# A two-pass graph layer pair: loads issued two steps sooner, x issued by SP alone, and 28 second-pass loads multiplied inside the first pass

## The chip, the cores and the metric

The kernel runs on one core of a Trainium2 chip. The metric is the device time of one execution in microseconds (us). The engines are named PE (matmul; PEld is its weight load), DVE, ACT, POOL and SP; SP and ACT issue all DMAs here.

## The reference

```
x1  = layernorm(x + 0.9 * (adj @ x) + 0.1 * h)          # adj 8192 x 8192, x and h 8192 x 128, float32
A   = adj + I;  d = rowsum(A) ** -0.5                   # layer 2
x2  = layernorm(x1 + (d[:,None] * A * d[None,:] @ x1) @ W.T + b)
```

Both layers multiply the same matrix, adj (268 MB), from the left. Layer 2 needs x1, scaled by d and multiplied by W: the kernel calls that product u, so that layer 2 is adj @ u plus small terms. A block of u is known only when layer 1 has finished those rows.

## The kernel before

The matrix is cut into 16 row blocks of 512 rows (numbered 0 to 15) and 8 column groups of 1024 columns. One **load** is one row block by one group, 2.1 MB, in four quadrants; SP issues two of them and ACT two. A load is used up in four **steps** of 256 columns each.

**What a step costs.** DVE turns the step's tile (32x32 transposes, in place, or for every third to fifth step into PSUM; lines 843 and 845). ACT rounds it to the fast float32 format (`a_hi`, line 711). POOL (line 485), or DVE where the tile went to PSUM (line 850), subtracts to get the rest (`a_lo`). PE multiplies: hi with the high and the low part of the other factor, lo with the high part, two column tiles each, so 6 matmuls of 512 columns for one accumulator (lines 574, 575, 581). A few steps are *direct*: the first step of a load that feeds layer 1 alone in row blocks 0 to 9, and of every load of the second pass, is multiplied in plain float32 (line 590) and needs neither ACT nor POOL.

**Order of the work.** `plan` writes the order down. The first pass goes through the row blocks. A load of it feeds layer 1 only (here called S, accumulator `acc_x`, 6 matmuls a step), or, where the group of u is known by then, both layers at once (D, `acc_x` and `acc_u`, 12 matmuls a step). Row block r has r // 2 D loads and the rest are S: 72 S and 56 D in all. The layer-2 sum of the D loads is stored to DRAM as `part`. The second pass, in the order of `SECOND_ROWS`, loads the 72 blocks again whose u was not known, adds `part`, and finishes the rows.

**Slots.** Every engine runs one program over the same slots, one slot a step. At slot t PE multiplies step t, POOL and DVE make lo of step t + 4, ACT makes hi of step t + 5, DVE turns step t + 6. Work on a finished row block is put at fixed offsets from its last step: `TAKE` 1 (ACT copies `acc_x` to the row buffer `feat`, line 721), `BACK` 2 (PE transposes it, line 635), and so on to `FETCH` 21.

**Places.** A load lies in one of three places of SBUF; a fourth lies in room not yet needed and serves until row block 8, and two more serve the second pass. A place is free when POOL and DVE are through with its last user. The slot at which a fetch is issued is the last step of that user:

```
issued = f.issue_at = max(SPL * f.user + SPL - 1 if f.user >= 0 else -1, issued)     # line 152, SPL = 4
```

ACT issues its two quadrants there, in its own instruction order behind `make_hi(t + LEAD_HI)` (lines 797 to 803); SP waits for a count from ACT and issues the other two (lines 463 to 467).

**Start.** x (4.2 MB) is read in 8 groups of four quadrants, two by SP and two by ACT (`load_x`, line 359). ACT issues all its x quadrants before `raise_x(0)` (lines 778 to 789), whose result DVE needs before its first turn (line 906).

Of the kernel before, what the change touches and what calls it, by code (L numbers as in the profile page):

```python
# [4 lines left out]

# [27 lines left out]
SECOND_ROWS = (0, 12, 1, 13, 2, 14, 3, 15, 4, 10, 5, 11, 6, 8, 7, 9)  # L33


def plan(rows, groups, steps_a_load):
    loads, first, second, fetches = [], [], [], []
# [11 lines left out]
    for row in range(rows):  # L49
        known = row // 2  # L50
        job = Job("first", row, row)
        first.append(job)
        late = {-(-(i + 1) * groups // known) - 1: i for i in range(known)}
        alone = iter(range(known, groups))
        both = iter(range(known) if row < rows - 1 else (1, 2, 3, 4, 0, 5, 6))
        for at in range(groups):
            fetch(Load(job, next(both) if at in late else next(alone), True, at in late))
    for number, row in enumerate(SECOND_ROWS):
        job = Job("second", number, row)
        second.append(job)  # L60
        for group in left[row]:
            fetch(Load(job, group, False, True))
    return loads, first, second, fetches


def graph_resnorm_kernel(nc, x, adj, h, W, b, out):
# [29 lines left out]
    LOADS, FIRST, SECOND, FETCHES = plan(BLOCKS, GROUPS, SPL)  # L96
# [39 lines left out]


# [8 lines left out]
    for f in FETCHES:  # L146
# [5 lines left out]
        issued = f.issue_at = max(SPL * f.user + SPL - 1 if f.user >= 0 else -1, issued)  # L152
# [11 lines left out]
    TURN_W, TAKE_W = 8, 9  # L164

# [4 lines left out]
    LATE_ROW = max(SECOND_ROWS[:LATE_SETS])  # L170

    def first_at(t, offset):
        return [job.row for job in FIRST if job.end + offset == t]

# [12 lines left out]
    with ctx:  # L187
# [97 lines left out]
        part_stored = sem("part_stored")  # L285
        u_made = sem("u_made")
# [72 lines left out]
        def load_x(eng, g, quadrants):  # L359
            for q in quadrants:  # L360
                eng.dma_start(x_raw(g)[q * Q:(q + 1) * Q, :, :], x_d[g, q]).then_inc(x_loaded[g], 16)  # L361

# [43 lines left out]

        def fetch_second(eng, mine, j):
            if j < LATE_SETS:
                eng.wait_ge(multiplied, PASS_STEPS)
                eng.wait_ge(part_stored, 32 * (LATE_ROW + 1))  # L410
                eng.wait_ge(resid_stored, 32 * (LATE_ROW + 1))
            elif j < SETS2:
# [14 lines left out]
        def row_transfers(eng, mine, t):  # L427
# [4 lines left out]
            for row in first_at(t, STORE_PART):  # L432
                store_part(eng, mine, row)
            for row in first_at(t, FETCH):
# [15 lines left out]
        def _(sp):  # L450
            load_x(sp, 0, SP_QUADRANTS)
            load_quadrants(sp, FETCHES[0], SP_QUADRANTS)
            load_x(sp, 1, SP_QUADRANTS)
            load_quadrants(sp, FETCHES[1], SP_QUADRANTS)
            load_x(sp, 2, SP_QUADRANTS)
            load_x(sp, 3, SP_QUADRANTS)
            load_quadrants(sp, FETCHES[2], SP_QUADRANTS)
            sp.dma_start(w_raw[:, :], W[:, :]).then_inc(w_loaded, 16)
            for g in range(4, GROUPS):
                load_x(sp, g, SP_QUADRANTS)  # L460
            sp.dma_start(b_bc[:, :], b.rearrange("(o f) -> o f", o=1).broadcast_to([P, F])).then_inc(b_loaded, 16)
            for t in range(SLOT0, SLOT1):
                for n, f in enumerate(FETCHES[FETCHED_FIRST:]):
                    if t == f.issue_at:
                        wait_places(sp, f)
                        sp.wait_ge(act_issues, n + 1)
                        load_quadrants(sp, f, SP_QUADRANTS)
                row_transfers(sp, SP_HALF, t)
# [83 lines left out]
        def _(pe):  # L552
# [4 lines left out]
            def begin_u(row):  # L557
                if row >= 2:
                    pe.wait_ge(part_ready, row - 1)

# [34 lines left out]
            def step(s):  # L595
# [3 lines left out]
                if job.kind == "first":  # L599
# [9 lines left out]
                    if load.with_u:  # L609
# [6 lines left out]
                        end.append(False)  # L616
                else:
# [83 lines left out]
        def _(act):  # L701
# [85 lines left out]
            for g in range(4, GROUPS):  # L787
                load_x(act, g, ACT_QUADRANTS)
            raise_x(0)
# [41 lines left out]
        def _(dve):  # L831
# [58 lines left out]

            def add_part(j):
# [15 lines left out]
            for t in range(SLOT0, SLOT1):  # L907
# [14 lines left out]
                for half in range(2):  # L922
                    for row in first_at(t, U_LOW[half]):
                        if row % 2 == 1:
                            u_low(row, half)
                for j in second_at(t, ADD2):
# [29 lines left out]
```

## Time and profile before

| | |
|---|---|
| time, median of 3 runs | 1675.15 us (1672.17 to 1675.45) |
| the profiled execution | 1676.51 us, span of its instructions 1674.7 us |
| busy: PE, POOL, DVE, ACT | 1540.5, 1266.4, 1215.4, 828.6 us |
| DMA | 454.41 MB, mean 271 GB/s |
| chain that ended last | PE 39%, DMA 25%, POOL 16%, issue 9%, DVE 5% |

The times of matmuls are modelled ends of a pipeline, so a busy PE may be PE that waits inside; the distance from one matmul's start to the next one's is the better measure. The chain spreads over four engines, so the stages have to be read apart. The stages used below are cut where PE ends a row block: row blocks 0 and 1 (to 159.3 us), 2 to 7 (to 526.9), 8 and 9 (to 666.8), 10 to 15 (to 1193.4), the second pass (to 1664.4), the rest.

### The profile page before, as it was taken

How to read it: one execution, taken by the hardware profiler on the slowest of the kernel's cores; microseconds unless marked ns; L12 is line 12 of the kernel's file. 1: busy time of each engine (PE TensorE's matmuls, PEld its weight loads, DVE VectorE, ACT ScalarE, POOL GpSimd, SP SyncE). 2: the span in 40 equal slices, each digit the busy share in tenths (PEclk: the TensorE clock that was granted, in tenths of full speed). 3: DMA queues.
4: the chain of work that ended last, by engine and by line, in shares of the span. 5: the costliest groups of instructions: out<-in, count | busy, mean ns of one | idle time of the engine just before them, and what ended most of it. 6: DMA issues, size and time to landing. Idle time of an engine off the chain costs nothing.

```text
span 1674.7 us, 19429 instructions
## 1 busy us (share of the span) xinstructions
PE 1540.5 (92%) x6361; PEld 1145.9 (68%) x6361; DVE 1215.4 (73%) x1393; ACT 828.6 (49%) x1007; POOL 1266.4 (76%) x659
## 2 busy tenths in 40 slices
PE   1789999999999999898989898999999999999997
PEld 0456677767777777686868687878767666666665
DVE  2888888777777665666656556655789988988996
ACT  1555656455555454545444445443555545545554
POOL 2999989878777677666566665566789988888996
PEclk9999999999999999999999999999999999999999
DMA  9899999999999878776767776768999999999993
GB/s 281 224 288 340 333 301 323 293 292 291 282 266 272 249 199 227 207 220 197 213 192 217 187 225 196 208 181 238 337 341 345 346 349 353 349 350 347 350 341 103
DMA packets 467844, 454.41 MB, mean 271 GB/s; under 512 B 16928, under 2 KB 459552, under 8 KB 467744
## 3 DMA queue, kind: packets, MB, share of 16 engines
q1 hardware_dynamic: 234016, 226.66, 46.4%
q10 hardware_dynamic: 233728, 226.53, 45.4%
q8 instruction: 50, 0.82, 0.2%
q14 instruction: 50, 0.41, 0.1%
HBM read 440.53 MB, written 12.58 MB: 271 GB/s over the span
## 4 chain that ended last, share of the span: by engine, by line
PE 39%; DMA 25%; POOL 16%; issue 9%; DVE 5%; ACTq 3%; ACT 2%; POOLq 0%; SPq 0%
DMA single<-in_adj_dram 25%; POOL a_lo L485 15%; PE acc_x L581 8%; PE acc_x L574 7%; PE acc_x L575 7%; PE acc_x L590 7%; DVE single L845 4%; PE acc_u L581 3%; PE acc_u L574 3%; PE acc_u L575 3%; ACTq L323 2%; DVE a_ps L843 1%; ACTq L361 1%; ACT a_hi L711 1%; PE acc_u L654 1%
## 5 line engine op out<-in xcount | busy, mean ns | idle before, releaser
L485 POOL TENSOR_TENSOR a_lo<-single,a_hi 128x1024 fp32r<-128x1024 f32 x499 | 1189.7, 2405 | 374.0 <-ACT a_hi L711 271.9
L845 DVE STREAM_TRANSPOSE single<-single 128x1024 f32<-128x1024 f32 x631 | 748.8, 1215 | 141.0 <-DMA single<-in_adj_dram 140.9
L711 ACT ACTIVATE a_hi<-single 128x1024 fp32r<-128x1024 f32 x499 | 523.7, 1057 | 534.6 <-DVE single L845 396.5
L574 PE MATMUL acc_x<-a_hi,xs 128*128 128x512 f32 x1000 | 424.8, 425 | 0.5 <-ACT a_hi L711 0.5
L575 PE MATMUL acc_x<-a_hi,xs 128*128 128x512 f32 x1000 | 393.5, 393 | 0.0
L581 PE MATMUL acc_x<-a_lo,xs 128*128 128x512 f32 x1000 | 361.8, 407 | 20.2 <-POOL a_lo L485 20.2
L850 DVE TENSOR_TENSOR a_lo<-a_ps,a_hi 128x1024 fp32r<-128x1024 f32 x169 | 205.5, 1216 | 177.9 <-ACT a_hi L711 95.3
L843 DVE STREAM_TRANSPOSE a_ps<-single 128x1024 f32<-128x1024 f32 x169 | 207.1, 1226 | 66.7 <-DMA single<-in_adj_dram 66.7
L711 ACT ACTIVATE a_hi<-a_ps 128x1024 fp32r<-128x1024 f32 x169 | 172.6, 1021 | 159.8 <-DVE a_ps L843 92.3
L581 PEld LDWEIGHTS acc_x<-a_lo,xs 128*128 128x128 f32 x1000 | 185.9, 191 | 73.2 <-POOL a_lo L485 30.6
L574 PEld LDWEIGHTS acc_x<-a_hi,xs 128*128 128x128 f32 x1000 | 190.3, 190 | 58.1 <-issue 15.4
L575 PEld LDWEIGHTS acc_x<-a_hi,xs 128*128 128x128 f32 x1000 | 190.3, 190 | 56.3 <-issue 17.8
L581 PE MATMUL acc_u<-a_lo,us 128*128 128x512 f32 x448 | 174.9, 390 | 0.0
L574 PE MATMUL acc_u<-a_hi,us 128*128 128x512 f32 x448 | 174.5, 390 | 0.0
L575 PE MATMUL acc_u<-a_hi,us 128*128 128x512 f32 x448 | 174.3, 389 | 0.0
L574 PE MATMUL acc_x<-a_hi,us 128*128 128x512 f32 x336 | 155.0, 461 | 0.0
L590 PE MATMUL acc_x<-single,x_whole 128*128 128x512 f32 x240 | 115.5, 604 | 33.8 <-DVE single L845 33.8
L590 PE MATMUL acc_x<-single,u_whole 128*128 128x512 f32 x288 | 135.2, 591 | 0.0
L575 PE MATMUL acc_x<-a_hi,us 128*128 128x512 f32 x336 | 132.6, 395 | 0.0
L581 PE MATMUL acc_x<-a_lo,us 128*128 128x512 f32 x336 | 109.7, 408 | 12.4 <-POOL a_lo L485 12.3
L581 PEld LDWEIGHTS acc_u<-a_lo,us 128*128 128x128 f32 x448 | 84.4, 188 | 18.3 <-issue 1.4
L574 PEld LDWEIGHTS acc_u<-a_hi,us 128*128 128x128 f32 x448 | 84.3, 188 | 17.7
(67 smaller groups left out, 829.5 us busy)
## 6 DMA issues: line engine op xcount, KB each, us to landing
single<-in_adj_dram SPq DMA_DIRECT2D x400, 512.0 KB, 9.0
single<-in_adj_dram ACTq DMA_DIRECT2D x400, 512.0 KB, 9.5
x_stage<-in_x_dram ACTq DMA_DIRECT2D x16, 128.0 KB, 9.4
x_stage<-in_x_dram SPq DMA_DIRECT2D x16, 128.0 KB, 9.1
rowbuf<-in_L_gnn_h_dram SPq DMA_DIRECT2D x16, 128.0 KB, 8.6
rowbuf<-in_x_dram SPq DMA_DIRECT2D x16, 128.0 KB, 8.7
rowbuf<-in_L_gnn_h_dram ACTq DMA_DIRECT2D x16, 128.0 KB, 8.2
rowbuf<-in_x_dram ACTq DMA_DIRECT2D x16, 128.0 KB, 8.4
```

The lines of the kernel that those rows point to most:

```text
L323: eng.dma_start(view_of(f)[q * Q:(q + 1) * Q, :, :], adj_d[load.row, :, :, col:col + QCOLS]).then_inc(loaded[f.place], 16)
L361: eng.dma_start(x_raw(g)[q * Q:(q + 1) * Q, :, :], x_d[g, q]).then_inc(x_loaded[g], 16)
L485: nc.gpsimd.tensor_tensor(in_bands(lo_tiles(s)), by_tile(a_view(s)), in_bands(hi_tiles(s)).bitcast(fp32), ALU.subtract).then_inc(lo_pool, 1)
L574: nc.tensor.matmul(bank[:, :], high[:, tile + t, :], moving, start=first and t == 0, stop=False)
L575: nc.tensor.matmul(bank[:, :], low[:, tile + t, :], moving, start=False, stop=False)
L581: done = nc.tensor.matmul(bank[:, :], high[:, tile + t, :], moving, start=False, stop=closes and t == PAIR - 1)
L590: done = nc.tensor.matmul(bank[:, :], whole[:, t, :], a_view(s)[:, :, t * Q:(t + 1) * Q], start=begin[0] and t == 0, stop=False)
L654: nc.tensor.matmul(acc_u[row % 2][:, :], w_t[:, :], in_row_order(turned_v[:, row % 2, :]), start=alone, stop=True).then_inc(self_added, 1)
L711: nc.scalar.activation(in_bands(hi_tiles(s)), source, ACT.Copy).then_inc(hi_ready, 1)
L843: nc.vector.transpose(ps_view(), by_tile(a_view(s))).then_inc(turned, 1)
L845: nc.vector.transpose(a_view(s), a_view(s)).then_inc(turned, 1)
L850: nc.vector.tensor_tensor(in_bands(lo_tiles(s)), ps_view(), in_bands(hi_tiles(s)).bitcast(fp32), ALU.subtract).then_inc(lo_dve, 1)
```

## The change

Three things:

- **Loads sooner.** A fetch is issued two slots before the last step of the place's last user. In the first pass that is the slot of that load's second step.
- **x by SP alone.** ACT issues no x. SP issues x group by group, each ahead of or behind the load that needs it; `raise_x(0)` on ACT stands behind two loads' quadrants only.
- **28 loads moved.** Row blocks 8 to 15 (hosts) multiply, between their own loads, loads of row blocks 0 to 7 for layer 2 (M, "middle", 6 matmuls a step, none direct). The sum goes to the `acc_u` bank that the host does not use; the `part` of that row block is fetched into `feat`, DVE adds, and it is stored again. S and D loads of a host stand in a new order. The second pass has 44 loads for the same 16 row blocks, in a new order.

```
-SECOND_ROWS = (0, 12, 1, 13, 2, 14, 3, 15, 4, 10, 5, 11, 6, 8, 7, 9)
+HOSTED = {8: "SDSDMDMSMMDS", 9: "SDSDMDMSMMDS", 10: "SDSDMDMMDDS", 11: "SDSDMDMMDDS",
+          12: "SDDDMDMMMDDS", 13: "SDDDMDMMMDDS", 14: "SDDDMDMMDDD", 15: "SDDDMDMMDDD"}
...
+SECOND_ROWS = (0, 1, 12, 2, 14, 3, 15, 8, 5, 9, 6, 10, 4, 11, 7, 13)
...
+    ISSUE_LEAD = LEAD_LO - 2
...
-        issued = f.issue_at = max(SPL * f.user + SPL - 1 if f.user >= 0 else -1, issued)
+        at = SPL * f.user + SPL - 1 - ISSUE_LEAD if f.user >= 0 else -1
+        if f.place >= LATE and f.user == LAST_X:
+            at = LATE_FREE + 3
+        issued = f.issue_at = max(at, issued)
...
+    MIDDLE_FETCH, MIDDLE_ADD, MIDDLE_STORE = 25, 3, 4
...
+        def fetch_middle(eng, mine, m):
+            eng.wait_ge(part_stored, 32 * (HOSTS + m))
+            eng.dma_start(feat[mine], part[MIDDLE[m].row][mine]).then_inc(middle_fetched, 16)
+
+        def store_middle(eng, mine, m):
+            eng.wait_ge(middle_ready, m + 1)
+            eng.dma_start(part[MIDDLE[m].row][mine], feat[mine]).then_inc(middle_stored, 16)
...
-            load_x(act, 0, ACT_QUADRANTS)
             load_quadrants(act, FETCHES[0], ACT_QUADRANTS)
-            load_x(act, 1, ACT_QUADRANTS)
             load_quadrants(act, FETCHES[1], ACT_QUADRANTS)
             act.wait_ge(consts_ready, 3)
             nc.scalar.activation(std[:, 0, :], ident[:, 0:R], ACT.Sqrt)
-            load_x(act, 2, ACT_QUADRANTS)
-            load_x(act, 3, ACT_QUADRANTS)
+            raise_x(0)
             load_quadrants(act, FETCHES[2], ACT_QUADRANTS)
-            for g in range(4, GROUPS):
-                load_x(act, g, ACT_QUADRANTS)
-            raise_x(0)
...
+            if row > HOSTS:
+                pe.wait_ge(middle_ready, row - HOSTS)          # begin_u
...
+                if row >= HOSTS:
+                    act.wait_ge(middle_stored, 32 * (row - HOSTS + 1))      # take_features
...
+            def add_middle(m):
+                dve.wait_ge(multiplied, MIDDLE[m].end + 1)
+                dve.wait_ge(middle_fetched, 32 * (m + 1))
+                nc.vector.tensor_tensor(feat, acc_u[(HOSTS + m + 1) % 2][:, :], feat, ALU.add).then_inc(middle_ready, 1)
```

**ACT at the start of the program.** `x_stage` takes x, `single0` to `single2` are the places of the first three loads, `xs<-x_stage` is `raise_x`, `a_hi` is `make_hi`. Before:

```order
L361 DMA x_stage_56<-in_x_dram 32x8x128 x2
L323 DMA single0_49<-in_adj_dram 32x16x256 x2
L361 DMA x_stage_56<-in_x_dram 32x8x128 x2
L323 DMA single1_50<-in_adj_dram 32x16x256 x2
L783 ACT_TABLE_LOAD
L783 ACTIVATE std<-ident 128x4
L361 DMA x_stage_56<-in_x_dram 32x8x128 x4
L323 DMA single2_51<-in_adj_dram 32x16x256 x2
L361 DMA x_stage_56<-in_x_dram 32x8x128 x8
L704 ACTIVATE xs<-x_stage_56 128x1024
L705 ACTIVATE x_whole_55<-x_stage_56 128x256
L711 ACTIVATE a_hi<-single0_49 128x1024 x2
```

Now:

```order
L358 DMA single0_49<-in_adj_dram 32x16x256 x2
L358 DMA single1_50<-in_adj_dram 32x16x256 x2
L843 ACT_TABLE_LOAD
L843 ACTIVATE std<-ident 128x4
L764 ACTIVATE xs<-x_stage_56 128x1024
L765 ACTIVATE x_whole_55<-x_stage_56 128x256
L358 DMA single2_51<-in_adj_dram 32x16x256 x2
L771 ACTIVATE a_hi<-single0_49 128x1024 x2
```

The 16 x transfers are gone from ACT's queue, and `raise_x(0)` stands ahead of the third load's quadrants.

**ACT at the start of row block 12**, three places in use, in turn. Before (the first row is step 0 of the load in `single0`, the second the fetch of the load after it):

```order
L711 ACTIVATE a_hi<-single0_49 128x1024
L323 DMA single1_50<-in_adj_dram 32x16x256 x2
L715 ACTIVATE rowbuf<-rowbuf 128x512
L711 ACTIVATE a_hi<-single0_49 128x1024
L711 ACTIVATE a_hi<-a_ps 128x1024
L711 ACTIVATE a_hi<-single0_49 128x1024
L711 ACTIVATE a_hi<-single1_50 128x1024
L323 DMA single2_51<-in_adj_dram 32x16x256 x2
```

Now (the first row is step 0 of the load in `single1`, `a_ps` being the PSUM copy of a turned tile; the fetch into `single0` is that of the load after next):

```order
L771 ACTIVATE a_hi<-a_ps 128x1024
L775 ACTIVATE rowbuf<-rowbuf 128x512
L771 ACTIVATE a_hi<-single1_50 128x1024 x2
L358 DMA single0_49<-in_adj_dram 32x16x256 x2
L771 ACTIVATE a_hi<-a_ps 128x1024
L771 ACTIVATE a_hi<-single2_51 128x1024 x2
L783 ACTIVATE rowbuf<-acc_x1 128x512
L771 ACTIVATE a_hi<-a_ps 128x1024
L358 DMA single1_50<-in_adj_dram 32x16x256 x2
```

Before, each fetch stands directly behind the first `a_hi` of the load that was fetched just before it. Now it stands behind the third `a_hi` of the load before that one, so the load fetched last need not have landed.

**PE in row block 8**, the last step of its second D load and the first two thirds of a step of its first M load:

```order
L626 MATMUL acc_x<-a_hi,xs 128x512
L627 MATMUL acc_x<-a_hi,xs 128x512
L626 MATMUL acc_u<-a_hi,us 128x512
L627 MATMUL acc_u<-a_hi,us 128x512
L633 MATMUL acc_x<-a_lo,xs 128x512
L633 MATMUL acc_u<-a_lo,us 128x512
L633 MATMUL acc_x<-a_lo,xs 128x512
L633 MATMUL acc_u<-a_lo,us 128x512
L626 MATMUL acc_u<-a_hi,us 128x512
L627 MATMUL acc_u<-a_hi,us 128x512
L626 MATMUL acc_u<-a_hi,us 128x512
L627 MATMUL acc_u<-a_hi,us 128x512
```

A step of an M load has the 6 matmuls of one accumulator only, between steps of 12. No such row stands in the kernel before.

## Rows read from the trace of the kernel before

**Rows 1.** The page: busy PE in 40 slices of 41.9 us, and GB/s moved.

```profile
PE   1789999999999999898989898999999999999997
GB/s 281 224 288 340 333 301 323 293 292 291 282 266 272 249 199 227 207 220 197 213 192 217 187 225 196 208 181 238 337 341 345 346 349 353 349 350 347 350 341 103
```

**Rows 2.** Busy time by stage, six stretches; last three columns clock, DMA share, GB/s.

```profile
0.00:159.30 159.30, 104.43 (x364) 67.70 (x365) 105.93 (x98) 70.31 (x85) 119.31 (x71) 0.99 0.98 280
159.30:526.90 367.60, 360.55 (x1525) 268.07 (x1525) 283.14 (x306) 200.78 (x248) 303.81 (x157) 1.00 1.04 299
526.90:666.80 139.90, 139.90 (x614) 108.96 (x613) 92.89 (x100) 69.55 (x85) 100.52 (x52) 1.00 0.82 228
666.80:1193.40 526.60, 489.23 (x2174) 397.57 (x2173) 317.21 (x332) 236.36 (x283) 330.96 (x173) 0.97 0.74 212
1193.40:1664.40 471.00, 445.74 (x1686) 303.21 (x1684) 412.98 (x546) 249.69 (x302) 411.34 (x207) 1.00 1.05 332
1664.40:1674.70 10.30, 0.67 (x5) 0.42 (x4) 3.25 (x14) 1.94 (x5) 0.42 (x2) 0.74 0.11 25
```

**Rows 3.** Timeline of the start, ACT, DVE and SP: start, duration, what.

```profile
18.64 11.51 ACTq L361 DMA_DIRECT2D x_stage<-in_x_dram  x8
30.20 1.06 ACT L704 ACTIVATE xs<-x_stage 128x1024 fp32r<-128x1024 f32 x1 [19.81 <-issue]
...
32.43 5.74 DVE L845 STREAM_TRANSPOSE single<-single 128x1024 f32<-128x1024 f32 x5
...
20.98 9.49 SPq L361 DMA_DIRECT2D x_stage<-in_x_dram  x8
```

**Rows 4.** Line 323, the first load's four issues, 1.6 to 2.2 us.

```profile
DMA to landing us min/median/max: 5.9/8.3/11.0
```

**Rows 5.** PE timeline, starts of single matmuls 48 apart, in D loads of row block 11.

```profile
824.63 0.39 PE L574 MATMUL acc_x<-a_hi,xs 128*128 128x512 f32 x1
...
835.51 0.39 PE L574 MATMUL acc_x<-a_hi,xs 128*128 128x512 f32 x1
```

**Rows 6.** PE timeline, second pass, direct steps that begin two loads in a row.

```profile
1274.69 1.88 PE L590 MATMUL acc_x<-single,u_whole 128*128 128x512 f32 x4
...
1280.53 1.88 PE L590 MATMUL acc_x<-single,u_whole 128*128 128x512 f32 x4
```

**Rows 7.** Timeline of ACT and DVE at the start of row block 12.

```profile
831.38 1.06 ACT L711 ACTIVATE a_hi<-single 128x1024 fp32r<-128x1024 f32 x1 [5.08 <-DVE single L845]
831.48 0.95 ACTq L323 DMA_DIRECT2D single<-in_adj_dram  x2
...
840.57 1.25 DVE L845 STREAM_TRANSPOSE single<-single 128x1024 f32<-128x1024 f32 x1 [3.51 <-DMA single<-in_adj_dram]
...
841.85 1.06 ACT L711 ACTIVATE a_hi<-single 128x1024 fp32r<-128x1024 f32 x1 [4.90 <-DVE single L845]
841.95 0.95 ACTq L323 DMA_DIRECT2D single<-in_adj_dram  x2
```

**Rows 8.** Waits of DVE in row blocks 10 to 15: us, times, longest.

```profile
DVE single L845 <- DMA single<-in_adj_dram: 112.5, 31, 5.5
DVE a_ps L843 <- DMA single<-in_adj_dram: 60.9, 15, 5.7
```

**Rows 9.** PE timeline, start of row block 10, with PE's idle time.

```profile
674.72 1.12 PE L635 MATMUL row_ps<-ident,rowbuf 128*128 128x128 f32 x4 [5.63 <-ACT rowbuf L721]
```

**Rows 10.** Inside the second pass: a stretch of 50 us, and DVE's three large groups.

```profile
1400.00:1450.00 50.00, 47.27 (x177) 31.64 (x176) 45.20 (x64) 26.08 (x31) 43.03 (x21) 1.00 1.10 351
...
L845 DVE STREAM_TRANSPOSE single<-single 128x1024 f32<-128x1024 f32 x239 | 279.9, 1211 | 0.0
L843 DVE STREAM_TRANSPOSE a_ps<-single 128x1024 f32<-128x1024 f32 x42 | 51.5, 1225 | 0.0
L850 DVE TENSOR_TENSOR a_lo<-a_ps,a_hi 128x1024 fp32r<-128x1024 f32 x42 | 51.2, 1219 | 48.9 <-ACT a_hi L711 48.7
```

**Rows 11.** The page: POOL's group, whole span; a DMA issue, us to landing last.

```profile
L485 POOL TENSOR_TENSOR a_lo<-single,a_hi 128x1024 fp32r<-128x1024 f32 x499 | 1189.7, 2405 | 374.0 <-ACT a_hi L711 271.9
...
part<-rowbuf ACTq DMA_DIRECT2D x16, 128.0 KB, 8.6
```

More of the change, by code:

```diff
@@ L30, in __init__ @@
         self.place = self.user = self.use = self.issue_at = None
-SECOND_ROWS = (0, 12, 1, 13, 2, 14, 3, 15, 4, 10, 5, 11, 6, 8, 7, 9)
+HOSTED = {8: "SDSDMDMSMMDS", 9: "SDSDMDMSMMDS", 10: "SDSDMDMMDDS", 11: "SDSDMDMMDDS",
+          12: "SDDDMDMMMDDS", 13: "SDDDMDMMMDDS", 14: "SDDDMDMMDDD", 15: "SDDDMDMMDDD"}
+MIDDLE_GROUPS = {8: (0, 1, 2, 3), 9: (0, 1, 2, 3), 10: (1, 2, 3), 11: (1, 2, 3),
+                 12: (2, 3, 4, 5), 13: (2, 3, 4, 5), 14: (3, 4, 5), 15: (3, 4, 5)}
+SECOND_ROWS = (0, 1, 12, 2, 14, 3, 15, 8, 5, 9, 6, 10, 4, 11, 7, 13)
 def plan(rows, groups, steps_a_load):
-    loads, first, second, fetches = [], [], [], []
+    loads, first, middle, second, fetches = [], [], [], [], []
     left = {row: list(range(row // 2, groups)) for row in range(rows)}
@@ L52, in plan @@
         first.append(job)
-        late = {-(-(i + 1) * groups // known) - 1: i for i in range(known)}
+        if row not in HOSTED:
+            late = {-(-(i + 1) * groups // known) - 1: i for i in range(known)}
+            alone = iter(range(known, groups))
+            for at in range(groups):
+                fetch(Load(job, late[at] if at in late else next(alone), True, at in late))
+            continue
+        extra = Job("middle", len(middle), row - 8)
+        middle.append(extra)
         alone = iter(range(known, groups))
         both = iter(range(known) if row < rows - 1 else (1, 2, 3, 4, 0, 5, 6))
-        for at in range(groups):
-            fetch(Load(job, next(both) if at in late else next(alone), True, at in late))
-    for number, row in enumerate(SECOND_ROWS):
-        job = Job("second", number, row)
-        second.append(job)
-        for group in left[row]:
+        hosted = iter(MIDDLE_GROUPS[row])
+        for kind in HOSTED[row]:
+            if kind == "M":
+                group = next(hosted)
+                left[extra.row].remove(group)
+                fetch(Load(extra, group, False, True))
+            else:
+                fetch(Load(job, next(both) if kind == "D" else next(alone), True, kind == "D"))
+    for number, row in enumerate(SECOND_ROWS):
+        second.append(Job("second", number, row))
+    todo = [(job, left[job.row]) for job in second]
+    todo[:2] = [(job, left[job.row][i:i + 2]) for i in (0, 2) for job in second[:2]]
+    for job, mine in todo:
+        for group in mine:
             fetch(Load(job, group, False, True))
-    return loads, first, second, fetches
+    return loads, first, middle, second, fetches
 def graph_resnorm_kernel(nc, x, adj, h, W, b, out):
@@ L433, in row_transfers @@
                 store_part(eng, mine, row)
+            for row in first_at(t, MIDDLE_FETCH):
+                if HOSTS <= row + 1 < BLOCKS:
+                    fetch_middle(eng, mine, row + 1 - HOSTS)
+            for m in middle_at(t, MIDDLE_STORE):
+                store_middle(eng, mine, m)
             for row in first_at(t, FETCH):
@@ L616, in step @@
                         end.append(False)
+                elif job.kind == "middle":
+                    if s == job.begin:
+                        begin_middle(job.number)
+                    if s % SPL == 0:
+                        pe.wait_ge(ul_ready, 2 * (load.group + 1))
+                    acc.append((acc_u[(HOSTS + job.number + 1) % 2], *u_tiles(load.group), None))
+                    begin.append(s == job.begin)
+                    end.append(s == job.end)
                 else:
```

34 lines of the change are left out of this document (21 added, 13 removed).

## The prediction

> **What bounds the kernel now.** I read the slices of the page first, then the busy time by stage, then one timeline per stage. The slices [rows 1] show three regimes: DMA moves 320 to 340 GB/s early, about 200 in the middle, 345 to 353 at the end, while PE looks busy throughout. So no single engine bounds the kernel, and the stages [rows 2] must be priced one by one.
>
> A clean pace for PE comes from starts, not from durations. In D loads 48 matmuls start in 835.51 - 824.63 = 10.88 us [rows 5], or 0.227 us each: 10.88 us for a D load, and 24 x 0.227 = 5.44 us for an S load without a direct step. Two loads with a direct step begin 1280.53 - 1274.69 = 5.84 us apart [rows 6]. I call these the floors.
>
> Row blocks 8 and 9 have 8 direct S loads and 8 D loads: 8 x 5.84 + 8 x 10.88 = 133.8 us, against 139.9 measured with PE busy throughout [rows 2]. The 6.1 us are the transposes and small products of two finished row blocks. Here PE is the bound.
>
> Row blocks 10 to 15 have 12 S and 36 D loads: 65.3 + 391.7 + 3 x 6.1 = 475.3 us, against 526.6 [rows 2]. **51 us are lost here**, at 212 GB/s, so not to bandwidth. The timeline shows how [rows 7]: ACT rounds the first step of a load at 831.38, issues the next load at 831.48, DVE can turn that one at 840.57, ACT rounds its first step at 841.85 and issues the next at 841.95. It is a ring with one load in flight at a time, 10.47 us a load, whatever PE needs. DVE waited for data 46 times for 173 us [rows 8], with 48 loads in this stage. A D load (10.88) hides the ring, an S load (5.44) does not; PE then stands still at the head of the next row block, as for 5.63 us behind ACT's copy [rows 9].
>
> The second pass moves 351 GB/s in its middle, PE busy 47.27 of 50 us and DVE 45.20 [rows 10]. A 2.097 MB load takes 2.097 / 0.351 = 5.97 us of DMA time, more than PE's 5.84, and each row block adds 0.79 MB of part, residual and output (2.2 us): 72 x 5.97 + 16 x 2.2 = 465 of the 471.0 us [rows 2]. DMA bounds it, DVE is close behind.
>
> At the start the first turn comes at 32.43 us [rows 3], though the first load landed by 2.2 + 11.0 = 13.2 [rows 4]. In between ACT spends 11.51 us on eight x issues, and `raise_x(0)` runs only at 30.20.
>
> **The change, part by part.** The sum is made against the profiled 1676.5 us, which lies 1.4 us above the median.
>
> *Start.* `raise_x(0)` no longer waits for x issues, so the first turn can come when the load lands, 32.4 - 13.2 = 19 us sooner. More can follow, as loads land in the order they are used: the stage moves 0.280 x 159.3 = 44.6 MB [rows 2], at 351 GB/s 127 us, so at most 32 us are to be had. Nothing is the other end. I take **-24**, between the 19 us that have a row and the limit. SP issues all 32 x quadrants instead of 16; x 4 to 7 now follow loads 3 to 6, and cover is the data rate itself.
>
> What SP pays for its 16 more x issues is the open price: at 9.49 / 8 = 1.19 us each [rows 3] it is 19 us of SP's time; at nothing, if those issues are slow only because the data ahead of them is still moving. I take nothing, since ACT's eight took still longer, 1.44 us each [rows 3], with half of the x work. The Trainium skill (DMA: Bandwidth & Descriptors, section "Issuing engines are not separate DMA queues") speaks against the change here: issuing from several engines saves issue time on the sequencers and nothing else, so one issuer should pay it all and win no bandwidth. By that rule this term would be -5 instead of -24; no row of this kernel shows SP alone.
>
> *Row blocks 2 to 7.* Four places, little waiting: 367.6 us. Earlier loads may take away a few waits: **-3** (0 to -10).
>
> *Row blocks 8 to 15.* Before 139.9 + 526.6 = 666.5 us. Now the same 44 D and 20 S loads and 28 M loads of 5.44: 8 x 5.84 + 40 x 5.44 + 44 x 10.88 = 743.0, plus 4 x 6.1 = 24.4 of row work: 767.4. The ring is opened: a fetch now needs the load before the last one, so two are in flight. With landing 9 us after issue (840.57 - 831.48), three turns of 1.2 us and one rounding of 1.06 follow, some 14 us for two loads, 7 us a load. The stage's mean is 767 / 92 = 8.3 us a load, so it fits, but a run of single loads (M S M M in row blocks 8 and 9, at 5.44) outruns it for some 4 x 1.6 = 6 us, of which ACT's and POOL's lead of 4 to 5 steps hides most. POOL makes two of three lo tiles there, the third being DVE's: 4 x 2.405 x 2/3 = 6.4 us a load [rows 11], again over 5.44 and covered by the D loads beside it, 84 x 6.4 = 538 us for all loads without a direct step, and under 60 for the other eight, of 767. For the stalls left I take 12 us, between none and the 51 lost before. **+113** (+101 to +152).
>
> The eight extra part fetches, adds and stores are costed at nothing: 4.2 MB, 12 us of DMA time where DMA is a third idle [rows 2], and 8 adds on DVE that PE does not wait for. Behind them wait `begin_u` of the next row block, 5 or more steps later, and ACT's `TAKE`, which must see the store landed. Only in row blocks 8 and 9 is that close: from the store's issue one D step and an S load pass, 2.7 + 5.84 = 8.5 us, and a store of this size takes 8.6 [rows 11]. If the cover is gone it is 1 to 3 us, twice, and it is in the 12.
>
> *Second pass.* 28 loads leave: at 351 GB/s 28 x 5.97 = 167 us, at the stage's mean of 332 GB/s [rows 2] 177 us. DVE keeps its row work: 413.0 busy less 28 loads at (279.9 + 51.5 + 51.2) / 70.25 = 5.45 us (281 turns are 70.25 loads), 152.5, leaves 260, and with all 48.7 us of its waits on ACT [rows 10] 309. That is as much as DMA's 471 - 167 = 304, with jobs of two loads where there were four to eight. I take 306: **-165** (-177 to -130). The last 10.3 us stay.
>
> **Sum:** 1676.5 - 24 - 3 + 113 - 165 = 1597.5; I say **1597 us**. A measurement of this kernel can tell some 0.2% from no change.
>
> **The rivals.**
>
> *The start gains little.* SP's 16 more x issues cost their 19 us, x arrives late for POOL, which subtracts from it in program order ahead of its lo steps, and the first row block waits. For it: 1.19 us an issue [rows 3]. Against it: ahead of load 3 SP has no more issues than before, 16 x quadrants and three loads' halves. It gives 1597 + 19 = 1616. This is where the Trainium skill's rule leads. Chance 0.12.
>
> *The second pass turns DVE-bound.* Each finished row block is a burst on DVE in program order, ahead of the next turns, and now every two or three loads. If each costs PE 2.5 us more, that is 16 x 2.5 = 40: 1637. For it: DVE is at 45.2 of 50 us [rows 10]. Against: its busy time falls faster than DMA's. Chance 0.12.
>
> *All goes well.* No stalls in the hosts, 32 us at the start: 1597 - 12 - 8 - 7 = 1570. Chance 0.10.
>
> *Slower: the ring stays closed.* In its new slot ACT still waits for POOL to be done with the place's last step (lines 298 and 308) before it may issue. If that wait, or landing itself, still holds each fetch until the load before has landed, every load of the hosts takes the ring's 10.47 us: 92 x 10.47 = 963 us in place of 779, and the kernel 1597 + 184 = 1781. The point where it decides: the hosts lose to the old kernel when their mean load exceeds (779 + 78) / 92 = 9.3 us. For it: three places and the same waits remain. Against: POOL is four slots ahead of PE by program, and PE was never held by POOL for long in D loads [rows 5]. A half-open ring would still be faster than before. Chance 0.04.
>
> The forecast's own case has 0.62.
>
> **How the numbers follow.** 1597 is the likeliest case; its own bounds give 1575 to 1625. The range takes in the good case's edge and both rivals that cost 19 to 40 us: **1568 to 1645**, leaving out the closed ring and cases where two mishaps meet, some 0.15. Faster by over 0.2%: all cases but the closed ring and a remainder, 0.95. Within 0.2%: 0.01. Slower: 0.04.
>
> **What would show it.** The first turn near 13 us, row block 1 done near 135. In row blocks 10 to 15 DVE's waits for data fall from 173 us to under 60, the granted clock rises from 0.97 to about 1.00, and DMA moves about 260 GB/s in the hosts, which take near 780 us. The second pass lasts near 306 us at about 345 GB/s. The prediction is wrong if issues of consecutive loads in the hosts still stand behind the last landing, if PE idles behind `begin_u` or `TAKE` for more than 3 us a row block, or if DVE never idles in the second pass while DMA falls below 320 GB/s.

## The result, and the profile after

The changed kernel takes **1627.22 us** (median of 4 runs, 1624.29 to 1633.04), the kernel before in the same comparison 1674.53. The ratio is **0.972** (95% interval 0.970 to 0.975): faster by 47 us. The forecast was 1597, range 1568 to 1645: right in sign and range, 30 us too fast. The profiled execution took 1624.29 us (span 1622.5).

Busy time by stage after, as [rows 2]; the fourth and fifth rows are the inside of row blocks 10 to 15 and the second pass:

```profile
0.00:159.40 159.40, 110.87 (x364) 72.87 (x365) 107.34 (x99) 69.82 (x85) 116.97 (x71) 0.91 1.10 283
159.40:526.60 367.20, 360.62 (x1525) 268.03 (x1524) 281.69 (x305) 199.20 (x249) 305.27 (x157) 1.00 1.04 300
526.60:711.20 184.60, 184.07 (x806) 144.95 (x805) 142.86 (x145) 101.81 (x116) 148.47 (x72) 1.00 0.97 268
711.20:1309.30 598.10, 588.45 (x2653) 480.41 (x2652) 444.13 (x445) 321.35 (x363) 463.06 (x228) 1.00 0.94 264
1309.30:1612.30 303.00, 278.65 (x1070) 190.02 (x1069) 266.78 (x418) 165.38 (x218) 250.17 (x139) 0.99 1.03 316
1612.30:1622.50 10.20, 0.66 (x4) 0.42 (x4) 3.22 (x14) 1.94 (x5) 0.42 (x2) 0.64 0.22 51
```

| stage | before | after | measured | forecast |
|---|---|---|---|---|
| row blocks 0 and 1 | 159.3 | 159.4 | 0 | -24 |
| row blocks 2 to 7 | 367.6 | 367.2 | 0 | -3 |
| row blocks 8 to 15 | 666.5 | 782.7 | +116 | +113 |
| second pass | 471.0 | 303.0 | -168 | -165 |

All of the error is in the first row. There PE's mean granted clock is 0.91, where it was 0.99, but its busy time grew by only 6.4 us, and it is idle for 48.5 of the 159, so the clock can explain little. DMA moves hardly more than before (283 GB/s for 280) though its queues are now full without a break (share 1.10 for 0.98). Before, they ran empty between loads, as from 64 to 68 us:

```profile
DMA packets 73, 0.06 MB, mean 16 GB/s; under 512 B 12, under 2 KB 73, under 8 KB 73
```

So the two equal times come about differently: before, a late first turn and queues that ran empty; now, queues that are full and slow.

**Row blocks 8 to 15.** The ring of [rows 7] is gone. ACT's fetches of two loads and DVE's first turn of the earlier one, in row block 12:

```profile
895.06 0.95 ACTq L358 DMA_DIRECT2D single<-in_adj_dram  x2
...
900.83 0.37 ACTq L358 DMA_DIRECT2D single<-in_adj_dram  x1
...
904.34 1.25 DVE L901 STREAM_TRANSPOSE single<-single 128x1024 f32<-128x1024 f32 x1 [0.72 <-DMA single<-in_adj_dram]
```

The second fetch goes out 3.5 us before the first load is turned: two loads are in flight. DVE's waits for data in row blocks 10 to 15 fall from the 173 us of [rows 8] to 36. PE's idle time behind ACT's copy at a row block's head, 5.63 us in [rows 9], is 6.2 us over all six:

```profile
DVE single L901 <- DMA single<-in_adj_dram: 25.2, 17, 3.4
...
DVE a_ps L899 <- DMA single<-in_adj_dram: 10.6, 8, 1.8
```

```profile
L695 PE MATMUL row_ps<-ident,rowbuf 128*128 128x128 f32 x24 | 3.9, 284 | 6.2 <-ACT rowbuf L783 6.2
```

**The start.** The timeline (POOL's first step on each x group, DVE's first turn, SP's x issues) shows the first turn at 18.81 instead of the 32.43 of [rows 3]. That head start is then lost: POOL waits for x group after x group, the second at 21.29, the third at 32.79. Even the first group, which SP has issued by 0.72 + 2.29 = 3.01 us, reaches POOL only at 12.66; in the kernel before (last fence line) it did so at 4.90.

```profile
12.66 1.88 POOL L524 TENSOR_TENSOR x_stage<-x_stage 128x1016 f32<-128x1016 f32 x1 [11.16 <-DMA x_stage<-in_x_dram]
21.29 1.88 POOL L524 TENSOR_TENSOR x_stage<-x_stage 128x1016 f32<-128x1016 f32 x1 [6.57 <-DMA x_stage<-in_x_dram]
...
32.79 1.88 POOL L524 TENSOR_TENSOR x_stage<-x_stage 128x1016 f32<-128x1016 f32 x1 [4.81 <-DMA x_stage<-in_x_dram]
...
18.81 4.62 DVE L901 STREAM_TRANSPOSE single<-single 128x1024 f32<-128x1024 f32 x4 [1.75 <-DMA single<-in_adj_dram]
...
0.72 2.29 SPq L498 DMA_DIRECT2D x_stage<-in_x_dram  x4
...
4.90 1.88 POOL L478 TENSOR_TENSOR x_stage<-x_stage 128x1016 f32<-128x1016 f32 x1 [3.39 <-DMA x_stage<-in_x_dram]
```

The waits of the first 125 us (us, times, longest) say the same: POOL for x, and ACT, which rounds x in program order, behind POOL.

```profile
ACT xs L764 <- POOL x_stage L526: 41.9, 7, 9.9
...
POOL x_stage L524 <- DMA x_stage<-in_x_dram: 28.7, 7, 11.2
```

Why x is late is the question for the DMA view. In a stretch where only SP's queue (q1) has packets, and one where ACT's (q10) has too:

```profile
DMA packets 614, 0.61 MB, mean 204 GB/s; under 512 B 16, under 2 KB 614, under 8 KB 614
...
q1 hardware_dynamic: 614, 0.61, 112.7%
```

```profile
DMA packets 1037, 1.03 MB, mean 343 GB/s; under 512 B 32, under 2 KB 1037, under 8 KB 1037
...
q1 hardware_dynamic: 518, 0.51, 55.3%
q10 hardware_dynamic: 519, 0.52, 54.9%
```

Both last 3 us (from 40 and from 52). In both all 16 engines are full; but a packet takes 1.127 x 16 x 3 us / 614 = 88 ns in the first and 1.102 x 16 x 3 / 1037 = 51 ns in the second. The engines are just as full, and as slow, from 6.5 to 11 us, while the first x group is under way beside ACT's half of the first load:

```profile
DMA packets 1180, 0.92 MB, mean 204 GB/s; under 512 B 42, under 2 KB 1180, under 8 KB 1180
...
q10 hardware_dynamic: 657, 0.66, 77.8%
q1 hardware_dynamic: 523, 0.26, 38.1%
```

So SP's issue time is not what holds x up: this group was issued long before. Something makes packets slow, and the runs below look for it.

### The profile page after: what moved, and what is told of

The parts are those of the page before. It is cut to its first block, busy times and chain, and to the rows that moved or that the text cites. A ratio compares the mean times of both kernels' runs of the same rounds, so it can differ in the third digit from the quotient of the medians.

```text
span 1622.5 us, 19672 instructions
## 1 busy us (share of the span) xinstructions
PE 1523.3 (94%) x6417; PEld 1156.7 (71%) x6417; DVE 1246.0 (77%) x1422; ACT 859.5 (53%) x1035; POOL 1284.3 (79%) x666
## 4 chain that ended last, share of the span: by engine, by line
PE 67%; POOL 11%; issue 7%; DVE 5%; DMA 4%; ACT 3%; SPq 3%; ACTq 1%; POOLq 0%; DVEq 0%
PE acc_x L633 11%; PE acc_x L626 11%; PE acc_x L627 11%; POOL a_lo L531 10%; PE acc_u L633 9%; PE acc_u L627 9%; PE acc_u L626 9%; PE acc_x L642 5%; DVE single L901 2%; SPq L498 2%; DMA x_stage<-in_x_dram 2%; ACT a_hi L771 2%; DMA single<-in_adj_dram 1%; SPq L358 1%; PE aux L723 1%
## 5 line engine op out<-in xcount | busy, mean ns | idle before, releaser
L906 DVE TENSOR_TENSOR a_lo<-a_ps,a_hi 128x1024 fp32r<-128x1024 f32 x190 | 231.6, 1219 | 250.6 <-PE acc_u L633 126.7
L771 ACT ACTIVATE a_hi<-a_ps 128x1024 fp32r<-128x1024 f32 x190 | 194.6, 1024 | 134.9 <-PE acc_u L633 55.8
L627 PE MATMUL acc_u<-a_hi,us 128*128 128x512 f32 x672 | 261.5, 389 | 0.0
L626 PE MATMUL acc_u<-a_hi,us 128*128 128x512 f32 x672 | 261.5, 389 | 0.0
L633 PE MATMUL acc_u<-a_lo,us 128*128 128x512 f32 x672 | 244.0, 390 | 0.5 <-POOL a_lo L531 0.5
L899 DVE STREAM_TRANSPOSE a_ps<-single 128x1024 f32<-128x1024 f32 x190 | 232.4, 1223 | 14.9 <-DMA single<-in_adj_dram 14.9
L633 PEld LDWEIGHTS acc_u<-a_lo,us 128*128 128x128 f32 x672 | 125.8, 188 | 28.3 <-issue 2.1
L626 PEld LDWEIGHTS acc_u<-a_hi,us 128*128 128x128 f32 x672 | 126.1, 188 | 26.4
L627 PEld LDWEIGHTS acc_u<-a_hi,us 128*128 128x128 f32 x672 | 126.1, 188 | 26.3
L642 PEld LDWEIGHTS acc_x<-single,x_whole 128*128 128x128 f32 x240 | 47.3, 198 | 56.2 <-issue 51.2
L642 PE MATMUL acc_x<-single,u_whole 128*128 128x512 f32 x176 | 82.8, 592 | 0.8 <-DVE xs L944 0.8
L626 PE MATMUL acc_x<-a_hi,us 128*128 128x512 f32 x168 | 77.5, 461 | 0.0
```

Of the source, the lines that this page charges most:

```text
L626: nc.tensor.matmul(bank[:, :], high[:, tile + t, :], moving, start=first and t == 0, stop=False)
L627: nc.tensor.matmul(bank[:, :], low[:, tile + t, :], moving, start=False, stop=False)
L633: done = nc.tensor.matmul(bank[:, :], high[:, tile + t, :], moving, start=False, stop=closes and t == PAIR - 1)
L642: done = nc.tensor.matmul(bank[:, :], whole[:, t, :], a_view(s)[:, :, t * Q:(t + 1) * Q], start=begin[0] and t == 0, stop=False)
L771: nc.scalar.activation(in_bands(hi_tiles(s)), source, ACT.Copy).then_inc(hi_ready, 1)
L899: nc.vector.transpose(ps_view(), by_tile(a_view(s))).then_inc(turned, 1)
```

## The experiments

### x on both queues, in the changed order

ACT issues quadrants 2 and 3 of each x group again, at the places where SP issues 0 and 1.

```
+            load_x(act, 0, ACT_QUADRANTS)
             load_quadrants(act, FETCHES[0], ACT_QUADRANTS)
+            load_x(act, 1, ACT_QUADRANTS)
             load_quadrants(act, FETCHES[1], ACT_QUADRANTS)
...
-                load_x(n)
+                load_x(sp, n, SP_QUADRANTS)
```

> The changed kernel with half of each x group's quadrants issued by ACT again, at the same places in the order (each group just ahead of the load it belongs to). Changed kernel: row blocks 0 and 1 end at 159.4 us, first turn 18.8. Theory 'one queue' (SP's queue carries all of x and half of every load, so that both land late while ACT's queue is ahead): the two queues are even again, POOL waits less for x, row blocks 0 and 1 end at 135 to 145, the kernel is 15 to 25 us shorter than the changed one. Theory 'issue time' (SP pays 1.2 to 2.2 us for each of its 32 x issues): 16 of them leave SP, much the same gain. Theory 'order' (x behind the loads it must precede, whoever issues it): no gain, 155 to 162.

Row blocks 0 and 1 end at 145.1, 14.3 us sooner; the rest is as in the changed kernel. 1610.87 us, ratio 0.966 (0.964 to 0.968). "Order" falls. The first turn now comes at 13.02, and POOL waits 11.4 us for x where it waited 28.7:

```profile
13.02 4.62 DVE L908 STREAM_TRANSPOSE single<-single 128x1024 f32<-128x1024 f32 x4 [0.41 <-DMA single<-in_adj_dram]
```

```profile
POOL x_stage L525 <- DMA x_stage<-in_x_dram: 11.4, 2, 8.3
```

Busy time of the stage, then DMA from 20 to 60 us, of this run and (last fence) of the changed kernel:

```profile
0.00:145.10 145.10, 106.77 (x364) 68.44 (x365) 107.55 (x98) 68.76 (x84) 116.75 (x70) 0.99 1.08 309
```

```profile
DMA packets 15769, 12.92 MB, mean 323 GB/s; under 512 B 637, under 2 KB 15768, under 8 KB 15768
```

```profile
DMA packets 13204, 10.73 MB, mean 268 GB/s; under 512 B 547, under 2 KB 13204, under 8 KB 13204
```

### x by SP alone, fewer loads on SP's queue

```
+        def sp_quadrants(f):
+            return (0,) if f.first < GROUPS else SP_QUADRANTS
+        def act_quadrants(f):
+            return (1, 2, 3) if f.first < GROUPS else ACT_QUADRANTS
```

> The changed kernel, x by SP alone as there, but of the first eight loads SP issues one quadrant and ACT three, so that the queues carry 1.05 and 1.57 MB a load in place of 1.57 and 1.05. Theory 'one queue': row blocks 0 and 1 end at 135 to 148, 10 to 25 us sooner than in the changed kernel, since the bytes in SP's queue decide. Theory 'issue time': all 32 x issues stay with SP, and only 8 of its 16 issues for loads leave it, which took well under 2 us each: 155 to 160, under 5 us gained. Theory 'order': no gain, 155 to 162.

167.7 us, 8.3 *more* than the changed kernel; 1636.09 us, ratio 0.981 (0.979 to 0.983). All three theories miss, "one queue" most. The DMA view of 24 to 28 us has both queues carrying the same bytes, full, at 207 GB/s:

```profile
DMA packets 851, 0.83 MB, mean 207 GB/s; under 512 B 23, under 2 KB 851, under 8 KB 851
...
q10 hardware_dynamic: 424, 0.42, 57.0%
q1 hardware_dynamic: 427, 0.41, 55.6%
```

So it is not the bytes of a queue. What the slow stretches share is where the data goes: a quadrant is 32 partitions of SBUF, and here SP's quadrant 0 and ACT's quadrant 1 both lie in partitions 0 to 63. New theory: either **half of the partitions** takes some 205 GB/s from DMA, and only both together the full rate. Before, SP's queue always wrote the lower half and ACT's the upper.

### Both queues into one half, and into opposite halves by another deal

On the kernel with x on both queues; the first two lines are one run, the third replaces the second in the other:

```
-        SP_QUADRANTS, ACT_QUADRANTS = (0, 1), (2, 3)
+        SP_QUADRANTS, ACT_QUADRANTS = (0, 2), (1, 3)
+        SP_QUADRANTS, ACT_QUADRANTS = (0, 2), (3, 1)
```

> The kernel of the run with x on both queues, but each load's quadrants dealt as (0, 2) to SP and (1, 3) to ACT, so that both queues write partitions 0 to 63 at the same time and then both 64 to 127; bytes, packets and issues per queue are the same. Theory 'halves' (packets to one half of the partitions alone move some 205 GB/s, as in the stretches of the changed kernel in which x for partitions 64 to 127 comes through SP's queue while ACT's loads go there too; full rate needs both halves): DMA stays near 205 GB/s with its queues full, the start's 45 MB take over 210 us, the second pass's 94 MB some 460 in place of 303, the kernel 2100 to 2300. Rival 'one queue' or 'small packets' (what counts is how many bytes or 512-byte packets a queue carries): nothing changes, 1605 to 1615.

> As the run before it, but quadrants (0, 2) for SP and (3, 1) for ACT, so that the queues write opposite halves again, though not the halves that they write in the changed kernel. Theory 'halves': as the run with x on both queues, 1600 to 1625, DMA 340 GB/s and more where it is full. Rival 'neighbours' (quadrants 0 and 2 or 1 and 3 must go together, by their place in DRAM): slow like the run before it, over 1900.

One half: 2035.18 us (one run, as in the next), with start 193.4 and second pass 441.9. Same bytes, packets and issues per queue, yet DMA falls to 225 GB/s in the second pass, and in 100 to 160 us to 221 with both queues full:

```profile
193.40:664.00 470.60, 393.07 (x1525) 282.34 (x1524) 282.62 (x302) 198.79 (x247) 305.17 (x158) 0.93 1.12 232
...
1581.20:2023.10 441.90, 320.31 (x1071) 207.24 (x1069) 271.80 (x421) 164.11 (x220) 255.55 (x142) 0.86 1.08 225
```

```profile
DMA packets 13889, 13.26 MB, mean 221 GB/s; under 512 B 455, under 2 KB 13886, under 8 KB 13886
...
q1 hardware_dynamic: 7024, 6.69, 57.3%
q10 hardware_dynamic: 6862, 6.54, 55.4%
```

"One queue" and "small packets" fall. My 2100 us was too slow, since 221 to 232 GB/s is above the 205 I took. (The means of whole stages, 225 and 232, also hold row transfers, and nothing ties the two queues to the same half at every moment.)

Opposite halves dealt anew: 1688.01 us, start 159.2, and 279 GB/s where the run with x on both queues had 323:

```profile
DMA packets 13816, 11.16 MB, mean 279 GB/s; under 512 B 576, under 2 KB 13815, under 8 KB 13815
```

Neither expectation holds. Far above 221, so the halves matter; below 323, perhaps because here each queue changes halves inside a load and the two do not do it at the same moment. But then stretches near 210 and near 345 should alternate, and the slices of this view, 1 us each, stay between 238 and 324:

```profile
GB/s 299 246 270 265 275 292 293 258 262 280 292 238 278 268 298 324 265 251 318 287 266 264 267 249 302 293 270 270 300 294 265 285 246 297 312 292 265 292 297 276
```

Why this deal is slower stays open.

Two stretches of the changed kernel bear on rivals that these runs leave. *Place in DRAM* (column strips of adj that lie side by side are slow together): from 6.5 to 11 us SP's queue carried x and ACT's adj, two different tensors, and DMA still moved 204 GB/s. *One queue alone is slow, whatever it writes*: from 36.4 to 37.3 and from 37.3 to 37.9 us only SP's queue has packets, those of the fourth x group:

```profile
DMA packets 339, 0.17 MB, mean 186 GB/s; under 512 B 21, under 2 KB 339, under 8 KB 339
...
q1 hardware_dynamic: 339, 0.17, 122.4%
```

```profile
DMA packets 310, 0.15 MB, mean 249 GB/s; under 512 B 18, under 2 KB 310, under 8 KB 310
...
q1 hardware_dynamic: 310, 0.15, 122.6%
```

The same queue, with packets of the same size, rises from 186 to 249 GB/s near the middle of the group, where quadrant 1 (partitions 32 to 63) gives way to quadrant 2 (64 to 95). That it is this place is read from the order of issue; the view does not name the partitions of a packet.

### The start of the kernel before, in the changed kernel

`load_x` and the order on SP and ACT as in the kernel before, all else as changed.

```
-            for n in range(FETCHED_FIRST):
-                load_x(n)
-                load_quadrants(sp, FETCHES[n], SP_QUADRANTS)
+            load_x(sp, 0, SP_QUADRANTS)
+            load_quadrants(sp, FETCHES[0], SP_QUADRANTS)
+            load_x(sp, 1, SP_QUADRANTS)
...
             raise_x(0)
-            load_quadrants(act, FETCHES[2], ACT_QUADRANTS)
```

> The changed kernel with the start of the kernel before: x on both queues, all of it up front, ACT's first rounding of x after all its issues. Theory 'two parts' (the changed start gains some 15 to 20 us by the earlier rounding and order, and loses as much by sending x through one queue): 157 to 161 us for row blocks 0 and 1 as in both kernels, the kernel within 4 us of the changed one. Rival 'both queues is all that matters': 143 to 148 as in the run with x on both queues. The rest, from row block 2 on, as in the changed kernel: 1140 to 1147 us to the end of row block 15.

Row blocks 0 and 1 take 158.9 us, row block 15 ends 1149.7 later (a miss of the 1140 to 1147 written down, which the changed kernel itself, with 1149.9, does not meet), 1620.36 us (one run). "Two parts" holds for the start: the changed order and the earlier rounding are worth 158.9 - 145.1 = 13.8 us, and x through one queue takes them back.

### The lead alone, and the change without the lead

First the kernel before with the lead (the diff); then the changed kernel with `ISSUE_LEAD = 0`. The two lines on `LATE` are part of the change too: they set the first fetch into each of the second pass's two extra places four slots later than before (`LATE_FREE + 3` for `LATE_FREE - 1`).

```
+    ISSUE_LEAD = LEAD_LO - 2
...
-        issued = f.issue_at = max(SPL * f.user + SPL - 1 if f.user >= 0 else -1, issued)
+        at = SPL * f.user + SPL - 1 - ISSUE_LEAD if f.user >= 0 else -1
+        if f.place >= LATE and f.user == LAST_X:
+            at = LATE_FREE + 3
+        issued = f.issue_at = max(at, issued)
```

> The kernel before with loads issued two steps sooner and nothing else: x on both queues and up front, no load of the second pass moved. Theory 'ring' (one load in flight at a time, 10.47 us each, is what row blocks 10 to 15 lost 51 us to): row blocks 8 to 15 take 620 to 635 us in place of 666.5, DVE's waits for data in row blocks 10 to 15 fall from 173 us to under 60, second pass and start as before, the kernel 1630 to 1645. Rival 'the loads of 5.44 us cost it' (PE stops behind ACT's and POOL's work on single loads, not behind landing): 655 to 670, the kernel within 10 us of before.

> The changed kernel with loads issued in the old slot, two steps later; all else as changed. Theory 'ring': every load of row blocks 8 to 15 takes at least the ring's 10.47 us, 92 x 10.47 = 963: these row blocks take 930 to 1000 us in place of 782.7, the kernel 1770 to 1840, slower than the kernel before. Rival 'lead is worth only the 51 us that were idle before': 820 to 840, the kernel 1665 to 1685.

Lead alone, row blocks 10 to 15 and the second pass: 

```profile
667.00:1143.10 476.10, 476.01 (x2174) 389.92 (x2173) 311.86 (x330) 235.87 (x281) 330.58 (x171) 1.00 0.81 229
1143.10:1632.20 489.10, 451.52 (x1686) 305.98 (x1685) 412.27 (x545) 250.45 (x302) 412.14 (x208) 0.99 1.06 320
```

PE is busy 476.0 of 476.1 us: the 51 us of [rows 2] are all recovered, and the floor worked out ahead, 475.3, is reached. DVE's waits for data are down to 3.1 us. But the second pass takes 18 us more, at 320 GB/s instead of 332, so the kernel gains only 26 us: 1642.17, ratio 0.984 (0.981 to 0.987).

Without the lead, row blocks 8 to 15 take 935.2 us, and the kernel is *slower* than before: 1773.98 us, ratio 1.063 (1.061 to 1.066). That is the ring again, but not in all of these row blocks as the theory said (92 x 10.47 = 963): the 68 loads of row blocks 10 to 15 take 734.9 us, 10.8 each, the 24 loads of row blocks 8 and 9 only 200.3, or 8.3 each. Row blocks 8 and 9, then 10 to 15, with most of DVE's turns in the latter (idle time and its cause last):

```profile
528.40:728.70 200.30, 187.75 (x805) 144.74 (x803) 140.05 (x142) 99.76 (x114) 145.29 (x71) 0.99 0.84 239
728.70:1463.60 734.90, 630.26 (x2653) 499.68 (x2654) 448.84 (x448) 323.49 (x366) 464.26 (x229) 0.92 0.75 218
```

```profile
L901 DVE STREAM_TRANSPOSE single<-single 128x1024 f32<-128x1024 f32 x187 | 228.5, 1223 | 160.5 <-DMA single<-in_adj_dram 160.5
```

### What the 28 moved loads are worth

The lead of the run before, for loads of the first pass only:

```
+        lead = 0 if LOADS[f.first].job.kind == "second" else ISSUE_LEAD
+        at = SPL * f.user + SPL - 1 - lead if f.user >= 0 else -1
```

> The kernel before with the two steps' lead for the loads of the first pass alone; the second pass keeps its old slot and all of its 100 loads, x is sent as before. Theory 'the 28 loads only change places' (inside row blocks 8 to 15 they add 782.7 - 616.0 = 166.7 us, or 5.95 each, and out of the second pass they take 168 us, or 6.0 each; what the change gains is the lead's 50 us in row blocks 10 to 15): row blocks 8 to 15 take 614 to 618 us, the second pass 468 to 478, the kernel 1620 to 1630 and ratio 0.970 to 0.976, as the changed kernel. Rival 'the second pass pays for the lead in the first' (it lost 18 us in the run with the lead alone): second pass 485 to 492, the kernel 1638 to 1645, ratio 0.980 to 0.987, and the 28 loads are worth those 16 us.

(The second pass of the kernel before has 72 loads, not 100 as that text says.) 1628.91 us, ratio 0.975 (0.973 to 0.977), against 0.972 (0.970 to 0.975) for the whole change: the intervals overlap. The second pass is back at 474.1 us and 330 GB/s, with the two lines on `LATE` still in, so the lead on its loads was what had cost it.

```profile
1142.70:1616.80 474.10, 445.12 (x1686) 301.83 (x1684) 411.28 (x544) 249.49 (x302) 410.03 (x207) 1.00 1.05 330
```

So the 28 loads add 782.7 - 616.0 = 166.7 us to row blocks 8 to 15 and take 474.1 - 303.0 = 171.1 us out of the second pass. They change places, 5.95 us against 6.1 each. The lead in the first pass makes nearly all of the change's gain, 41 of 47 us. The lead with the new start and without the 28 loads was not run.

### Looking for more: where the lead should end

On the kernel with x on both queues, the lead only for loads of the first pass (first run), or also for the first 8 or 18 of the second; between them the base once more.

```
+        lead = 0 if LOADS[f.first].job.kind == "second" and SPL * f.first >= PASS_STEPS + SPL * 18 else ISSUE_LEAD
```

> The run with x on both queues, with the two steps' lead for loads of the first pass and for those multiplied inside it only; loads of the second pass keep the old slot. Theory 'lead hurts a full queue' (the second pass is bound by DMA, and with the lead it moved 320 GB/s in place of 334 in the kernel before that had the lead alone): the second pass falls from 303.0 to 288 to 297 us, the kernel to 1595 to 1605, ratio to before 0.957 to 0.963. Rival 'its first loads pay it back' (the run without lead had a second pass of 303.1 too): 301 to 305, ratio 0.964 to 0.968.

> The run with x on both queues once more, as the base of the two beside it. All theories: row blocks 0 and 1 in 143 to 147 us, second pass 302 to 304, ratio to before 0.963 to 0.968.

> x on both queues; the lead kept for the first pass and the first 8 loads of the second, the old slot after them. Theory 'two effects' (the change of slot leaves one gap in the loads, which costs while the second pass still builds up its five places, and after it the steadier queue moves 345 in place of 338 GB/s): second pass 296 to 302, ratio 0.960 to 0.965. Rival 'a gap is a gap' (it costs the same wherever it lies, and the pass ends no sooner): 302 to 306, ratio 0.963 to 0.968.

> As the run before it, with the lead kept for the first 18 loads of the second pass. Theory 'two effects': second pass 297 to 301, ratio 0.960 to 0.965. Rival 'a gap is a gap': 302 to 306, ratio 0.963 to 0.968.

| run | median us | ratio to before | second pass, profiled |
|---|---|---|---|
| lead to the end (base) | 1610.76 | 0.962 (0.960 to 0.965) | 310.9 |
| base, earlier run | 1610.87 | 0.966 (0.964 to 0.968) | 303.0 |
| first pass only | 1610.40 | 0.964 (0.962 to 0.966) | 304.6 |
| and 8 loads | 1612.59 | 0.962 (0.961 to 0.964) | 302.8 |
| and 18 loads | 1610.31 | 0.961 (0.959 to 0.963) | 298.6 |

Inconclusive: no version can be told from the base, whose own second pass varies by 8 us (the 310.9 belongs to an execution of 1619.22 us, the slowest of its five). The GB/s slices (7.8 us each) of the second pass with the lead in the first pass only show why "lead hurts a full queue" did not pay: 334 to 356 from the fourteenth slice to the end of the loads, but 276 to 305 in several of the first ten.

```profile
GB/s 349 296 287 276 349 369 332 296 305 296 326 350 327 341 347 338 347 343 348 354 343 341 347 352 356 341 342 345 351 334 349 344 350 344 342 346 341 179 2 34
```

All five beat the changed kernel and the kernel before. The simplest, x on both queues, is the one to keep: 1611 us.

## Why the prediction came out as it did

- **Row blocks 8 to 15 (+113, measured +116): right, with its mechanism.** Two loads in flight, DVE's waits 36 us where under 60 was forecast, clock 1.00, 264 to 268 GB/s. The lead alone reaches PE's floor; without it the ring returns. Stalls above the floor were 782.7 - 767.4 = 15 us for the 12 taken.
- **Second pass (-165, measured -168): right.** DVE was busy 266.8 us in it, where 260 was worked out. DMA moved 316 GB/s as a mean, not the 345 that was to be the sign: only 95.88 MB moved inside the stage (below), where 44 x 2.097 + 16 x 0.79 = 104.9 are needed, so about 9 MB had landed before it began, and its last 20 us move little. The time came out all the same, since it was worked out as the old stage less 28 loads, and the old stage (332 GB/s as a mean, 351 in its middle) had such ends too.

```profile
GB/s 307 302 345 349 354 320 319 341 347 322 339 322 353 319 352 312 344 344 365 337 327 337 360 360 340 338 345 362 353 334 328 337 354 329 354 317 335 118 2 35
DMA packets 96714, 95.88 MB, mean 316 GB/s; under 512 B 4090, under 2 KB 92340, under 8 KB 96692
```

- **Row blocks 2 to 7 (-3, measured -0.4) and the tail:** right within the noise.
- **The start (-24, measured 0): the step that failed.** It said "at 351 GB/s 127 us, so at most 32 us are to be had", and "cover is the data rate itself". The first turn did come 13.6 us sooner (not 19: x itself was late; with x on both queues it came at 13.02, as forecast), and the earlier rounding and order are worth 14 us by themselves (145.1 against 158.9). But the data rate was not the cover: with all of x in SP's queue, x for partitions 64 to 127 meets ACT's half of the loads there (6.5 to 11 us, by the order of issue), and when ACT's queue runs out only one half is written (40 to 43 us). DMA moves 204 GB/s in both. That takes back the 14 us. The other 10 us were never there: with x on both queues the stage still moves 309 GB/s, not 351.
- **The rival "the start gains little"** came true in its effect, x late for POOL, which 28.7 us of waits show, but not by its price: not 19 us of SP's issue time, since the DMA queues were never short of work (share 1.10 over the stage). The rule of the Trainium skill (DMA: Bandwidth & Descriptors, section "Issuing engines are not separate DMA queues") led to 1616 us, nearer to the measured time than my 1597, yet its reason does not hold in this kernel: the same 32 x issues on two queues moved 323 GB/s in place of 268 from 20 to 60 us and gave 14 us. A page that I had not weighed does bear on it: the Trainium skill (SBUF — State Buffer, section "Door 1: The DMA port swizzle") says that partitions 0 to 63, like 64 to 127, reach only 8 of SBUF's 16 DMA ports, some 218 GB/s. The traces nearly agree: 186 to 207 GB/s where the loads or x fill one half alone, 221 over 60 us of the run that deals both queues into one half.
- **"Slower: the ring stays closed", 1781 us,** did not happen. The run without the lead took 1774 us, but that this is so near is luck: the sum counts 963 us for row blocks 8 to 15, which took 935.2, since the ring does not hold in row blocks 8 and 9, and it counts 24 us gained at the start, where nothing was.
- **"DVE-bound" and "all goes well"** did not happen. What the sum by stages hid is that +113 and -165 were mostly one term with two signs: the 28 loads alone would have been forecast as 28 x 5.44 + 12 - 167, about nothing, and the lead as -51. The experiments show just that.
- **The range.** "Its own bounds give 1575 to 1625" does not follow from the bounds of the terms, which add up to 1558 (1676.5 - 32 - 10 + 101 - 177) and 1698 (1676.5 + 152 - 130). The measured 1627 lies just outside those 1575 to 1625; it is inside the range because that was widened for rivals of 19 to 40 us, and what used up the room was a mechanism that none of them had.

## What to carry to other kernels

Before giving one queue work that two shared, look where in SBUF each queue writes: two queues that each serve one half of the partitions are worth keeping, and a DMA view with full queues at 200 GB/s is the sign that one half is written alone. Moving work from one stage to another pays only the difference between its prices in the two, even where the stages have different limits: price the same load in both before moving it (5.95 and 6.1 us here). A fetch that waits for a buffer should be issued so early that two are in flight; here that was worth 50 us in row blocks 10 to 15.

## What the runs showed of the hardware that was not expected

- DMA into one half of the partitions ran at 186 to 221 GB/s with all engines full, into both at 323 to 351 with each queue in its own half. Packets of 1 KB took 88 ns in the first case and 51 in the second. The place in DRAM was not varied by itself. But x, whose quadrants are pieces of 128 KB in a row and no column strips as adj's are, is slow in the same way: from 36 to 38 us of the changed kernel its 512-byte packets are alone, and the DMA view gives 209 GB/s (the short rise to 249 is in it), or 1.222 x 16 x 2 us / 838 = 47 ns each. In the run with x on both queues, from 2 to 4 us, they took 28 ns (1051 packets of both queues, share 0.918).

```profile
DMA packets 838, 0.42 MB, mean 209 GB/s; under 512 B 52, under 2 KB 838, under 8 KB 838
...
q1 hardware_dynamic: 838, 0.42, 122.2%
```

- Issuing loads two steps sooner where DMA is the bound made the old second pass of 72 loads slower, 489 against 471 to 474 us, at 320 instead of 330 GB/s. Why is open: with 44 loads the effect could not be told from the scatter.
